# Tile 0 taken ahead of tile 1 from the feed-forward block to the experts, and the centring of the folded keys merged into their weights

## What was changed

`wq` is no longer turned by an identity: the product's right side is the centring matrix with its rows multiplied by the norm weights, made by GpSimd, so that the folded keys come out scaled and centred and ScalarE copies them straight to `w_sim`. The scaling, the centring product and VectorE's copy go. The second half of `wq` is turned later. In the second attention the context is projected once (`project_keys`, before the feed-forward), and scores multiply the residual by it; `project_tile` goes. The hidden values of tile 0 are gated, rounded and turned in halves, and tile 0's contraction, residual, scores and softmax stand ahead of tile 1's in every engine's list. Tile 1's exponential and what follows it stand after tile 0's similarities.

```diff
@@ GpSimd
+            tt(centre_norm[:], centre[:], norm_col[:].broadcast_to([P, P]), ALU.mult).then_inc(centre_norm_ready, 1)
@@ TensorE
-            def project_tile(t):
+            def project_keys():
                 pe.wait_ge(w_qk_ready, 2)
-                pe.wait_ge(xsT_ready, t + 1)
-                mm(ring[0][:, t * 512 + P:t * 512 + 2 * P], w_qk[:, 1, :], xsT[:, 0, t * P:(t + 1) * P],
-                   start=True, stop=True).then_inc(kq_mm, 1)
+                pe.wait_ge(ternT_ready, 1)
+                mm(ring[0][:, 0:SEQ], w_qk[:, 1, :], ctxT[:], start=True, stop=True).then_inc(kq_mm, 1)
             def scores_tile(q):
-                pe.wait_ge(kqT_ready, q + 2)
-                mm(scored[1][q][:, 0:SEQ], kqT[:, q * P:(q + 1) * P], ctxT[:], start=True, stop=True).then_inc(scores_mm, 1)
+                pe.wait_ge(kqT_ready, 2)
+                pe.wait_ge(xsT_ready, q + 1)
+                mm(scored[1][q][:, 0:SEQ], xsT[:, 0, q * P:(q + 1) * P], kvT[:], start=True, stop=True).then_inc(scores_mm, 1)
@@ def turn_wq(j, to):
-                    last = turn(to[:, i * P:(i + 1) * P], wq_in[:, (EC * j + i) * P:(EC * j + i + 1) * P], ident[:])
+                    last = mm(to[:, i * P:(i + 1) * P], wq_in[:, (EC * j + i) * P:(EC * j + i + 1) * P],
+                              centre_norm[:], start=True, stop=True)
@@ TensorE's order from the FFN on
             fold_keys(0)
-            fold_keys(1)
             turn_ternary(bank[1], 2)
+            turn_wq(1, flat(summed[:]))
+            fold_keys(1)
+            turn_hidden(0, 0)
+            turn_hidden(0, 1)
             fold_keys(2)
...
+            contract(0, 0)
+            contract(0, 1)
+            fold_keys(3)
+            turn_xs(0, 0)
+            fold_keys(4)
             turn_down(0)
+            scores_tile(0)
+            turn_hidden(1, 0)
+            fold_keys(5)
+            fold_keys(6)
+            contract(1, 0)
+            pe.wait_ge(downT_ready, 1)
+            turn_probs(1, 0)
+            fold_keys(7)
             turn_down(1)
...
             turn_xs(0, 1)
-            pe.wait_ge(w_folded_ready, 1)
-            mm(ring[1][:, 512:512 + SIMW], centre[:], w_folded[:], start=True, stop=True).then_inc(w_sim_mm, 1)
-            project_tile(1)
-            pe.wait_ge(downT_ready, 2)
-            turn_probs(1, 0)
+            attend(1, 0)
             scores_tile(1)
-            attend(1, 0)
-            keep_warm(10, spare_fold)
+            keep_warm(3, spare_value)
             turn_xs(1, 0)
-            turn_probs(1, 1)
             pe.wait_ge(w_sim_ready, 1)
-            keep_warm(5, spare_fold)
+            keep_warm(8, spare_fold)
@@ TensorE after the similarities of tile 0
+            pe.wait_ge(downT_ready, 2)
+            turn_probs(1, 1)
+            less(0, sim_hm[:, 0, :, 0, :], sim_hi_ready, rest_mm)
             attend(1, 1)
-            less(0, sim_hm[:, 0, :, 0, :], sim_hi_ready, rest_mm)
             keep_warm(8, spare_sum)
             turn_xs(1, 1)
@@ ScalarE
-            for t in range(T):
-                silu_of(t)
+            for part in range(2):
+                silu_of(0, slice(part * INNER // 2, (part + 1) * INNER // 2))
+            silu_of(1, slice(0, INNER))
+            load_table(ACT.Exp)
             ternary(2, bank[1])
-            load_table(ACT.Exp)
...
+            turned_hidden(0)
+            turned_hidden(1)
+            turned_wq(1, flat(summed[:]))
+            turned_xs(0, 0)
             turned_down(0)
+            exponential(1, 0)
+            turned_probs(1, 0)
+            turned_xs(0, 1)
+            act.wait_ge(keys_folded, EC)
+            cp(w_sim[:], bank[0]).then_inc(w_sim_ready, 1)
             turned_down(1)
-            turned_xs(0, 0)
-            project_tile(0)
-            act.wait_ge(keys_folded, EC)
-            nc.scalar.activation(w_folded[:], bank[0], ACT.Copy, scale=norm_col[:, 0:1]).then_inc(w_folded_ready, 1)
-            turned_xs(0, 1)
-            exponential(1, 0)
-            project_tile(1)
-            turned_probs(1, 0)
-            exponential(1, 1)
             turned_xs(1, 0)
-            turned_probs(1, 1)
...
             scores_of(0)
+            exponential(1, 1)
             high_of(0)
+            turned_probs(1, 1)
             mid_of(0)
             turned_xs(1, 1)
             normalised(0)
@@ VectorE
             largest(1)
             scale_of(0)
+            contracted(0)
             unit_of(1)
+            residual_sum(1, 0)
             inverse_unit(1)
             step_of(1)
-            rounded(1)
+            statistics_of_tile(0)
+            rounded(1, 0)
             scale_of(1)
-            contracted(0)
-            residual_sum(1, 0)
-            dve.wait_ge(hh_turned, 2)
+            maximum(1, 0)
+            scaled_maximum(0)
+            dve.wait_ge(hh_turned, 3)
...
             best_halves(0, 0)
+            best_halves(0, 1)
+            best_half(0)
+            inverse_sum(1, 1)
+            gate_over_sum(1, 1)
+            tails(0, 0)
             residual(1, 1, xs)
             residual_sum(2, 1)
-            best_halves(0, 1)
-            best_half(0)
+            tails(0, 1)
             mean_square_of_tile(1)
-            tails(0, 0)
-            tails(0, 1)
```

More of the change, by code:

```diff
@@ L110, in flamingo_core @@
         projected = [summed[:, 0, :], ring[0][:, 0:P]]
+        contraction = [ring[1][:, 0:P], ring[0][:, 2 * P:3 * P]]
         sums = [summed, work.rearrange("p (c t) -> p c t", t=P)]
@@ L141, in flamingo_core @@
         keysT = sb("keysT", [P, 2, 2, P])
-        w_folded = sb("w_folded", [P, SIMW])
+        centre_norm = sb("centre_norm", [P, P])
         w_sim = sb("w_sim", [P, SIMW])
@@ L167, in flamingo_core @@
         kqT = sb("kqT", [P, SEQ])
+        kvT = sb("kvT", [P, SEQ])
         v = sb("v", [P, 2, T, P])
@@ L206, in flamingo_core @@
         theta = sb("theta", [P, T, HEADS])
-        warm_in = sb("warm_in", [P, P], BF16)
+        warm_in = sb("warm_in", [P, 4 * P], BF16)
         weight = sb("weight", [P, UNITS, NE])
@@ L229, in flamingo_core @@
             "ternT_ready", "c_down_ready", "keys_turned", "keysT_ready", "wq_turned", "wqT_ready", "down_turned"))
-        downT_ready, keys_folded, w_folded_ready, w_sim_mm, w_sim_ready = map(sem, (
-            "downT_ready", "keys_folded", "w_folded_ready", "w_sim_mm", "w_sim_ready"))
+        downT_ready, keys_folded, centre_norm_ready, w_sim_ready = map(sem, (
+            "downT_ready", "keys_folded", "centre_norm_ready", "w_sim_ready"))
         ln_stats, ln_aggr, ln_eps_added, rstd_ready, xhat_ready, ctx_turned, ctxT_ready, v_mm, v_ready = map(sem, (
@@ L386, in _ @@
             pick_rows()
+            pool.wait_ge(dve_const, 4)
+            pool.wait_ge(norm_ready, 1)
+            tt(centre_norm[:], centre[:], norm_col[:].broadcast_to([P, P]), ALU.mult).then_inc(centre_norm_ready, 1)
             pool.wait_ge(floor_sq_ready, 1)
@@ L430, in keep_warm, with keep_busy @@
                 for _ in range(times):
-                    mm(to, warm_in[:], warm_in[:], start=True, stop=True, skip_group_check=True)
+                    mm(to, warm_in[:, 0:P], warm_in[:, 0:P], start=True, stop=True, skip_group_check=True)
+            def keep_busy(times, to):
+                for _ in range(times):
+                    mm(to, warm_in[:, 0:P], warm_in[:], start=True, stop=True, skip_group_check=True)
+            spare_half = flat(summed[:, 4:8, :])
             spare_sum = summed[:, 7, :]
@@ L439, in fold @@
                 pe.wait_ge(w_inT_ready, layer + 1)
-                mm(ring[1][:, layer * P:(layer + 1) * P], w_inT[:, 2 * layer, :], w_inT[:, 2 * layer + 1, :],
+                a, b = ((0, 1), (3, 2))[layer]
+                mm(ring[1][:, layer * P:(layer + 1) * P], w_inT[:, a, :], w_inT[:, b, :],
                    start=True, stop=True).then_inc(w_qk_mm, 1)
@@ L506, in turn_wq @@
                 pe.wait_ge(wq_landed[j], 16)
+                pe.wait_ge(centre_norm_ready, 1)
                 for i in range(EC):
-                    last = turn(to[:, i * P:(i + 1) * P], wq_in[:, (EC * j + i) * P:(EC * j + i + 1) * P], ident[:])
+                    last = mm(to[:, i * P:(i + 1) * P], wq_in[:, (EC * j + i) * P:(EC * j + i + 1) * P],
+                              centre_norm[:], start=True, stop=True)
                 last.then_inc(wq_turned, 1)
@@ L527, in gate_and_up, with turn_hidden, contract @@
                        start=True, stop=True).then_inc(done, 1)
[L529 to L534, removed]
-                last.then_inc(hh_turned, 1)
[L537 to L541, removed]
+            def turn_hidden(t, part):
+                chunks = range(part * IC // 2, (part + 1) * IC // 2) if t == 0 else range(IC)
+                pe.wait_ge(hh_rounded, part + 1 if t == 0 else 3)
+                at = 0 if t == 0 and part == 0 else 512
+                for i, c in enumerate(chunks):
```

(119 more changed lines are left out.)

4 lines of the change are left out of this document (removed).

## The computation

```python
x = x + tanh(g_xattn[0]) * causal_attention(layernorm(x), ctx, ctx, WK, WV, WQ)
x = x + tanh(g_ffn[0])  * ternary_ffn(layernorm(x), w_gate, w_up, w_down)   # weights to -1,0,1; activations to 8 bits
x = x + tanh(g_xattn[1]) * attention(layernorm(x), ctx, Wq, Wkv)
# experts, on layernorm(x)
x_norm = h * rsqrt(mean(h * h) + eps) * norm_w
q = (x_norm @ wq).reshape(T, 8, 2, 128)
sim = einsum('thpd,hkpd->pthk', q, keys)            # 32 keys for each half
scores = top16(top16(sim[0]) + top16(sim[1]))       # 16 of the 1,024 pairs
hidden = gelu(x_norm @ expert_down[idx].T) * relu(scores)
x = x + tanh(g_ffn[1]) * einsum('thk,thkd->td', hidden, expert_up[idx])
```

## Where the time went without the edit

| | |
|---|---|
| median of 3 executions | 79.25 us (78.93 to 80.55) |
| profiled execution | 78.01 us, span 76.5 us on the slowest core (75.8 to 76.5 over the cores) |
| granted TensorE clock | 1.0 on all cores |
| PE busy | 67.0 us (88%) |
| DVE busy | 59.5 us (78%) |
| ACT busy | 42.5 us (56%) |
| POOL busy | 34.6 us (45%) |

### One profiled run, no edit

How to read it: one execution, slowest core, us unless ns; L and a number is a source line. 1 busy time by engine, 2 the same in 40 slices (tenths; PEclk the granted TensorE clock), 3 DMA queues, 4 the chain that set the end, 5 groups by cost and what they waited for, 6 DMA issues and landing times.

```text
span 76.5 us, 1957 instructions; the slowest of 8 cores (75.8 to 76.5 us)
## 1 busy us (share of the span) xinstructions
PE 67.0 (88%) x531; PEld 54.9 (72%) x531; DVE 59.5 (78%) x278; ACT 42.5 (56%) x80; POOL 34.6 (45%) x50
## 2 busy tenths in 40 slices
PE   1998999989896988998699899979999878999970
PEld 1987778878695976477558667627947767999960
DVE  1373366888887887664789979999999889999930
ACT  0704356699579835536699997959989170000000
POOL 4525600015000003201878999599999999200000
DMA  0756799996000000000000000000000000000001
GB/s 0 207 133 158 227 239 185 354 312 183 4 4 0 0 0 9 0 0 4 0 0 0 4 9 4 0 0 0 0 0 0 0 9 0 0 4 0 18 16 34
DMA packets 5408, 4.05 MB, mean 53 GB/s; under 512 B 277, under 2 KB 5014, under 8 KB 5398
## 3 DMA queue, kind: packets, MB, share of 16 engines
q1 hardware_dynamic: 5110, 3.80, 18.0%
q10 hardware_dynamic: 288, 0.13, 0.6%
HBM read 3.80 MB, written 0.13 MB: 51 GB/s over the span
## 4 chain that ended last, share of the span: by engine, by line
PE 37%; issue 16%; DVE 14%; POOL 12%; ACT 10%; DMA 6%; DVEq 1%; ACTq 1%; POOLq 0%
PE work L709 8%; DMA w_in<-in_L_xattn_WQ 6%; POOL weight L378 6%; POOL weight L398 4%; PE summed L723 3%; PE ring L723 3%; DVE top L1314 2%; DVE hh L1229 2%; ACT sim_hm L802 2%; ACT sim L802 2%; DVE gw L1387 2%; PE summed L431 2%; ACT splitT L802 1%; PE ring L649 1%; POOL cand L362 1%
## 5 line engine op out<-in xcount | busy, mean ns | idle before, releaser
L378 POOL TENSOR_TENSOR weight<-sim 128x1024 f32<-128x1024 f32 (+1 forms) x8 | 13.4, 1697 | 0.0
L329 POOL TENSOR_TENSOR rstd<-var_eps,mhalf 128x1 f32<-128x1 f32 x4 | 2.3, 572 | 16.5 <-DVE var_eps L1086 12.8
L709 PE MATMUL summed<-ident,weight 128*128 128x128 f32 x64 | 7.8, 273 | 0.5 <-POOL weight L398 0.5
L431 PE MATMUL summed<-warm_in 128*128 128x128 bf16 x63 | 6.8, 278 | 1.6 <-DVE warm_in L1042 1.6
L709 PEld LDWEIGHTS summed<-ident,weight 128*128 128x128 f32 x64 | 7.1, 141 | 1.3 <-issue 0.9
L709 PE MATMUL work<-ident,weight 128*128 128x128 f32 x64 | 7.3, 273 | 0.1
L431 PEld LDWEIGHTS summed<-warm_in 128*128 128x128 bf16 x63 | 6.0, 130 | 1.9 <-issue 1.6
L709 PEld LDWEIGHTS work<-ident,weight 128*128 128x128 f32 x64 | 7.0, 141 | 0.3 <-issue 0.3
L398 POOL TENSOR_TENSOR weight<-weight,mask 128x1024 uint32<-128x1024 uint32 x3 | 7.1, 2364 | 0.0
L1378 DVE SCALAR_TENSOR_TENSOR weight<-ring,theta,weight 128x1024 f32<-128x1024 f32 x5 | 6.3, 1279 | 0.2 <-ACT weight L802 0.2
L806 ACT ACT_TABLE_LOAD x4 | 5.1, 1283 | 2.2 <-DVE warm_in L1042 2.1
(11 more groups left out here) (227 smaller groups left out, 168.9 us busy)
## 6 DMA issues: line engine op xcount, KB each, us to landing
wq_in<-in_L_ffn_wq SPq DMA_DIRECT2D x2, 512.0 KB, 8.9
down_in<-in_L_ffn_expert_down SPq DMA_DIRECT2D x1, 512.0 KB, 10.9
up<-in_L_ffn_expert_up SPq DMA_DIRECT2D x1, 512.0 KB, 11.4
ffn_in<-in_L_ffn_w_gate SPq DMA_DIRECT2D x1, 256.0 KB, 5.2
ffn_in<-in_L_ffn_w_up SPq DMA_DIRECT2D x1, 256.0 KB, 6.8
ffn_in<-in_L_ffn_w_down SPq DMA_DIRECT2D x1, 256.0 KB, 5.3
keys_in<-in_L_ffn_keys SPq DMA_DIRECT2D x1, 256.0 KB, 6.4
xin<-in_x SPq DMA_DIRECT2D x1, 128.0 KB, 2.8
```

The lines of the kernel that those rows point to most:

```text
L329: tt(rstd[:, t:t + 1], var_eps[:, t:t + 1], mhalf[:, t:t + 1], ALU.pow).then_inc(rstd_ready, 1)
L378: return tt(weight[:, u, a * NK:b * NK].rearrange("p (i j) -> p i j", j=NK), half[:, 0, a:b].unsqueeze(2).broadcast_to([P, b - a, NK]), ha ...
L431: mm(to, warm_in[:], warm_in[:], start=True, stop=True, skip_group_check=True)
L709: last = mm(sums[t][:, c, :], weight[:, u, c * P:(c + 1) * P], ident[:], start=(at == 0 and c % 4 == 0), stop=(at == HEADS - 1 and c % 4 = ...
```

## Timing with the edit

The edit cost 1.1% of the run time.

The changed kernel took 79.92 us, median of 20 executions (78.48 to 81.82), beside 79.37 us for the kernel before (20 executions, 78.05 to 81.41). The ratio is 1.0109 with a 95% interval of 1.0056 to 1.0161, so it is slower by about 0.87 us (0.0109 x 79.37). The ratio leaves executions out that a lower TensorE clock on one die had disturbed, which is why it is larger than the ratio of the two medians, though five of the seven that it keeps of the changed kernel still have a core at a lower clock.

A forecast was written before the change was run, and what follows sets the result against it. It took a chain of short steps between TensorE, ScalarE and VectorE as the bound, with VectorE nearly gapless from the first selection. Terms -1.5 and +1.6 moved that selection about 0.1 us: 79.2 us, range 78.0 to 80.1.

The forecast's parts named there:

- gain of 1.5 us at tile 0: Tile 0's second-attention residual and similarities, expected about 1.5 us earlier, after some of the earlier savings come back.
- loss of 1.6 us at tile 1: Tile 1's exponential and probability copy move behind the similarities on ScalarE, making the stretch to its turned-residual copy about 1.6 us longer.
- the stretch that the forecast looked at: From tile 0's residual after the feed-forward (27.27 us) to VectorE's first selection (45.73 us), in the kernel before.
- That time moves with the first selection of VectorE: From the first selection (45.73 us) VectorE works almost without a gap, so total time follows that selection's start.
- tile 0's residual after the feed-forward layer 1.2 us earlier: At 27.27 us in the kernel before: no longer behind tile 1's rounding, so 1.2 us earlier.
- The missing projection: The projection at 28.63 us, with its copy about 0.9 us, leaves tile 0's path to the scores.
- 0.6 us that I let the later steps give back: After tile 0's scores: some gain returns because the turn of its probabilities stands behind tile 1's contraction; 0.6 us.
- VectorE's list only as a risk: Tile 1's residual, also behind VectorE's tail search, another microsecond late, with only 1 us gained earlier: 80.4 us.
- That nothing moves ahead of that stretch: Before tile 0's residual after the feed-forward: the prediction named no gain or loss there.
- VectorE and GpSimd start earlier and then wait: At tile 0's candidates: both engines start over a microsecond earlier, then wait.

## Afterwards

### Why the prediction was wrong: the middle nearly right, the front not looked at

The forecast was 79.2 us, no change to speak of, as the sum of a gain of 1.5 us at tile 0 and a loss of 1.6 us at tile 1. Measured was 0.87 us more than before (ratio 1.0109, interval 1.0056 to 1.0161). The time itself, 79.92 us, lay in the range of 78.0 to 80.1 us, but the change was slower by more than its interval where next to none was forecast. The forecast's own terms, -1.5 and +1.6, give 79.35 us from 79.25, not 79.2; that slip is small beside the miss.

**The main cause** is three fixed delays, 0.81 us on a core that has them all: 0.34 us by a late start of TensorE's warm-up, 0.17 us by a VectorE instruction held up beside GpSimd's new product (on five of eight cores, in each of two traces), and 0.30 us by tile 1's late residual. The first two, up to 0.51 us, lie ahead of the stretch that the forecast looked at. With the first two undone and tile 1's residual moved forward on ScalarE and VectorE, cores at the full TensorE clock took 75.55 us, beside 76.1 us for the kernel before and 76.7 us for the changed one. Falls of the clock, which came about twice as often with the change (26 of 96 core executions, before 32 of 232), add to it by an amount that the executions do not separate.

1. **That time moves with the first selection of VectorE: right.** From it to VectorE's last instruction the two kernels take 28.45 and 28.46 us.

2. **Gain of 1.5 us at tile 0: right in sum, wrong in its parts, so partly luck.** The similarities came 1.6 us earlier, counted from the rounded tokens. I had put tile 0's residual after the feed-forward layer 1.2 us earlier, because it stood behind tile 1's rounding. It came only 0.70 us earlier. In the kernel before its contraction ended at 26.91 us and it started at 27.27, so the rounding held it 0.36 us at most; with the change that gap is 0.12 us. The halves gave 0.71 us, since the contraction could start before all hidden values were copied, and took 0.25 us back, since the contraction then lasted 0.64 us instead of 0.39. The missing projection gave 0.81 us (from the residual to the scores 1.53 us, before 2.34), nearly the 0.9 that I had put. Of the 0.6 us that I let the later steps give back, none was: from the scores to the similarities took 5.77 us, before 5.86. The two misses cancelled.

3. **Loss of 1.6 us at tile 1: mis-sized, it was 1.9.** The stretch from the similarities to the copy of tile 1's turned residual went from 3.23 to 5.13 us. I put it down to ScalarE's order and named VectorE's list only as a risk. Both held the residual: with the warm-up tile small and the product on ScalarE, tile 1's exponential ahead of the similarities made the first selection 0.28 us later, not earlier, and with tile 1's residual moved forward in VectorE's list as well it came 0.88 us earlier than with neither, the full-clock cores at 75.55 us beside 76.1 for the kernel before. VectorE's list alone was not put right in any run. So -1.6 + 1.9 gives +0.30 us where I had +0.1.

4. **That nothing moves ahead of that stretch: wrong, and the larger part of the miss.** The forecast put nothing ahead of that stretch and never spoke of two lines of the change. One, which the diff above leaves out, makes the warm-up tile 512 columns wide instead of 128, and no product uses the added ones; its write takes 0.48 us, not 0.17. TensorE starts 0.40 us later with a list of fillers that leaves no room: on core 0 the second product that turns `w_in` starts at 6.02 us, before at 5.62. Only that line put into the kernel before makes it 1.0045 times as long (1.0028 to 1.0062), 0.35 us, with the first projection at 8.46 us in place of 8.11.

5. **The product moved to GpSimd was not free.** This is the second of the two lines. VectorE's rounding of 512 columns took 0.65 us beside it on five of eight cores, and 0.48 us on all eight with the product on ScalarE, where the way to the rounded tokens was 0.2 us shorter (11.06 or 11.07 us, beside 11.26 to 11.28). By the Trainium skill (SBUF — State Buffer, "Who interferes with whom"), a `tensor_scalar` on VectorE can run in a mode that takes the port pair it shares with GpSimd, and the one that issues second waits until the first is done. The trace agrees that the second to issue is the one that loses: on core 0 the product began 0.03 us ahead and the rounding took 0.66 us, and on core 3 the rounding began 0.05 us ahead, took 0.48 us, and the product took 0.68 us instead of 0.40. The trace differs in how much: on core 0 the product, 13.73 to 14.13, had 0.37 us to go when the rounding began at 13.76, and the rounding lost 0.18.

6. **VectorE and GpSimd start earlier and then wait: right.** GpSimd's first candidates of tile 0 come 1.66 us earlier (17.63 us after the rounded tokens, before 19.29). VectorE waits 1.58 us ahead of the first selection, before 0.24; GpSimd 1.95 us ahead of tile 1's candidates, before 0.98.

### What to carry to other kernels

Read every line of a diff for where it stands in the first microseconds too: a constant written larger than it is used, and a small product on an idle engine, cost more here (up to 0.51 us) than the step in the middle that the change was about (0.30 us). When work is moved off one engine's list to let another tile pass, look for the same work in the lists of all engines that hand it on; putting ScalarE's right and not VectorE's made the first selection 0.28 us later, both made it 0.88 us earlier. Filler products count as part of the schedule: a reordering that drops them needs a look at the granted clock of every core over many executions, not at one trace.

### What the runs showed of the hardware that I had not expected

- TensorE's clock falls on single cores in single executions. With the six fillers behind tile 0's contraction taken from the kernel before, the clock fell in 30 of 96 core executions and in every execution, with them in 32 of 232 on the same chip. A fall that begins near 27 us puts the first selection 1.1 us later in the kernels with the change (27.25 or 27.26 us after the rounded tokens with the product on ScalarE, beside 26.14). TensorE was not idle ahead of it: busy 1.82 of 2 us from 24 to 26 us, the same as on a core of that execution that did not fall, and 1.87 in the kernel before. So this busy time does not show the risk. The Trainium skill (TensorE: Matmul & The Clock Gate, "What's actually happening") says that the clock is set by how busy TensorE has been recently. The run without the fillers agrees in direction (30 of 96 beside 32 of 232).
- Chips differ in it. The kernel before fell in 1 of 128 core executions on one chip and in 32 of 232 on another, and its median was 77.74 us on the first and 79.44 us on the second. The time of eight cores is that of the slowest, so a fall on any one of them sets it: with the large warm-up tile undone and nothing else, all four executions had one, and the kernel took 79.32 us beside 77.74 although its full-clock cores were only 0.5 us longer. How much of the measured 0.87 us belongs to such falls can't be told apart from these executions. Where none fell, the changed kernel took 78.90 us (one execution) and the kernel before 78.18 us (median of nine on the same chip), 0.7 us apart.
- Not every fall has to do with the change: in the kernel with the fillers put back, both falls of the profiled execution came between 13 and 18 us, and on cores 4 and 7 of the changed kernel's profile between 12 and 17 us, well ahead of the stretch that the change reorders. Core 3 of that profile fell near 27 us.
